# Stage three of a graph-attention and feed-forward kernel: weights loaded earlier, a pair's work in another order

### Which function is being tuned?

```python
def gat_conv(x, src, dst, W, a_src, a_dst, bias):
    h = (x @ W).reshape(n, H, C)
    al_s = jnp.einsum('nhc,hc->nh', h, a_src)
    al_d = jnp.einsum('nhc,hc->nh', h, a_dst)
    e = jax.nn.leaky_relu(al_s[src] + al_d[dst], NEG_SLOPE)
    emax = jax.ops.segment_max(e, dst, num_segments=n)
    w = jnp.exp(e - emax[dst])
    denom = jax.ops.segment_sum(w, dst, num_segments=n)
    out = jax.ops.segment_sum(h[src] * (w / denom[dst])[:, :, None], dst, num_segments=n)
    return out.reshape(n, H * C) + bias

h = jax.nn.relu(gat_conv(layernorm(x), src, dst, W1, a_src1, a_dst1, b1))
h = jax.nn.relu(gat_conv(h, src, dst, W2, a_src2, a_dst2, b2))
x = x + h @ Wfc + bfc

y = layernorm(x)
top_p, _ = jax.lax.top_k(softmax(y @ Wg), 2)
top_p = top_p / jnp.sum(top_p, axis=-1, keepdims=True)
for i in range(2):
    g = gelu(einsum('btd,edf->ebtf', y * top_p[..., i:i + 1], W1f) + b1f, approximate=False)
    out = out + einsum('ebtf,efd->btd', g, W2f) + sum(b2f)
x = x + out
```

### Which lines change?

The connection weights `wfc` get a place of their own and are loaded at the start of stage two; the feed-forward weights take the memory behind them, which stage two uses for its bias rows and its stores, and are loaded at the start of stage three. Their high and low parts are made in the first turn of the loop of stage three. In a turn, the edge chain of the next pair (`turn_masked`, `turn_onehot`, `target_values` and what follows) goes to the head, and the second tile's `feed_out`, `gelu_high`, `gelu_low` and `finish` go to the turn after, where that pair is called `o` (two before `s`); the loop has one turn more. `gate` is split into `gate_top` and the rest, `gate_gelu` into `gate_tanh` and `gelu`. GpSimd does the second tile's `roots` at the head of the next turn. The core of the diff:

```diff
-        f1_raw = only_b.take("f1_raw", [P, KD, 2, FG])
-        f2_raw = only_b.take("f2_raw", [P, KF, D])
-        wfc_raw = Space(nc, only_b.end).take("wfc_raw", [P, KH, D])
+        wfc_raw = only_b.take("wfc_raw", [P, KH, D])
+        feed_raw = Space(nc, only_b.end)
+        f1_raw = feed_raw.take("f1_raw", [P, KD, 2, FG])
+        f2_raw = feed_raw.take("f2_raw", [P, KF, D])
...
# sync: wfc is loaded ahead of stage two's loop, f1, wg and f2 behind it, after
+                sp.dma_start(wfc_raw[:, :, :], wfc.rearrange("(k p) n -> p k n", p=P)).then_inc(wfc_in, 16)
...
+                sp.wait_ge(wc_lo_done, 1)
+                for u in range(2):
+                    x_load(pair_of(0, 1), u)
...
-                sp.dma_start(wfc_raw[:, :, :], wfc.rearrange("(k p) n -> p k n", p=P)).then_inc(wfc_in, 16)
-                sp.wait_ge(wc_lo_done, 3)
...
# gpsimd, stage three
+                    for q in range(PAIRS + 1):
+                        p, s, m = (pair_of(q + i, 1) for i in (-1, 0, 2))
+                        if p and 1 in p.us:
+                            roots(p, 1)
+                        if m:
+                            gather(m, table2, slot_index(m))
+                        if s:
+                            bias_x(s, 0)
...
+                        if s:
+                            roots(s, 0)
...
# tensor, fast_c
-                    pe.wait_ge(wc_hi_done, 3)
-                    pe.wait_ge(wc_lo_done, 3)
-                    pe.wait_ge(c_const, 1)
-                    for q in range(PAIRS + 1):
+                    pe.wait_ge(wc_hi_done, 1)
+                    pe.wait_ge(wc_lo_done, 1)
+                    for q in range(PAIRS + 2):
+                        o, p, s, n = (pair_of(q + i, 1) for i in (-2, -1, 0, 1))
                         if s:
                             connect(s, 0, range(0, 4))
+                        if n:
+                            turn_masked(n, 2 * (q - 1))
+                            turn_onehot(n)
+                        if o and 1 in o.us:
+                            feed_out(o, 1, o.t(0) + 2)
                         if two:
                             aggregate(s, 1)
+                        if n:
+                            target_values(n)
...
                         if p:
                             for u in p.us:
-                                turn_x2(p, u, PAIRS + min(q + 1, PAIRS))
+                                turn_x2(p, u, PAIRS + min(q + 2, PAIRS))
                         if s:
                             connect(s, 0, range(4, KH))
                         if two:
                             turn_mixed(s, 1)
-                        if n:
-                            turn_masked(n, 2 * q)
-                            turn_onehot(n)
                         if p:
                             feed_in(p, 0, p.t(0))
+                        if n:
+                            sum_weights(n)
                         if two:
                             connect(s, 1, range(0, 4))
                         if n:
-                            target_values(n)
+                            aggregate(n, 0)
                         if ptwo:
                             feed_in(p, 1, p.t(0))
-                        if n:
-                            sum_weights(n)
+                        if two:
+                            connect(s, 1, range(4, 6))
                         if p:
                             turn_gelu(p, 0, PAIRS + min(q + 2, PAIRS))
                         if two:
-                            connect(s, 1, range(4, KH))
-                        if n:
-                            aggregate(n, 0)
+                            connect(s, 1, range(6, KH))
+                        if n:
+                            turn_mixed(n, 0)
                         if p:
                             feed_out(p, 0, p.t(0) + len(p.us))
                         if ptwo:
                             turn_gelu(p, 1, PAIRS + min(q + 2, PAIRS))
-                        if n:
-                            turn_mixed(n, 0)
-                        if ptwo:
-                            feed_out(p, 1, p.t(0) + len(p.us))
...
# vector, fast_c: one turn of the loop as it now stands
+                        if o:
+                            finish(o, 0)
+                        if o and 1 in o.us:
+                            gelu_low(o, 1)
+                        if n:
+                            maximum(n)
+                            shifts(n)
+                        if o and 1 in o.us:
+                            finish(o, 1)
+                        if n:
+                            edge_logits(n)
                         if two:
                             mix(s, 1)
...
+                        if m:
+                            match(m)
+                        if n:
+                            scale_low(n)
+                        if p:
+                            gate_top(p, 0)
+                        if n:
+                            sums(n)
                         if p:
                             gate(p, 0)
                         if n:
+                            shares(n)
+                            blend(n, 0)
                         if p:
                             gelu_sum(p, 0)
                         if n:
+                            mix(n, 0)
+                        if q == 0:
+                            feed_weights_low()
+                        if ptwo:
+                            gate_top(p, 1)
                         if p:
                             gelu_low(p, 0)
                         if ptwo:
                             gate(p, 1)
                         if n:
+                            relu_low(n, 0)
                         if ptwo:
                             gelu_sum(p, 1)
                         if two:
                             residual(s, 1)
...
# scalar, fast_c: one turn of the loop as it now stands
+                        if o and 1 in o.us:
+                            gelu_high(o, 1)
+                        if n:
+                            targets(n)
+                            spread(n)
+                        if ptwo:
+                            normalise(p, 1)
+                        if n:
+                            weigh_own(n)
                         if p:
                             for u in p.us:
                                 x2_high(p, u)
+                        if n:
+                            weigh(n)
+                            scale_high(n)
                         if two:
                             relu(s, 1)
+                        if q == 0:
+                            feed_weights_high()
+                        if m:
+                            mask(m)
                         if p:
+                            gate_tanh(p, 0)
...
                         if p:
+                            gelu(p, 0)
+                        if n:
+                            scale_first(n, 0)
+                        if p:
                             gelu_high(p, 0)
                         if ptwo:
+                            gate_tanh(p, 1)
                         if n and 1 in n.us:
                             scale_first(n, 1)
                         if ptwo:
+                            gelu(p, 1)
                         if n:
                             relu(n, 0)
```

More of the change, by code:

```diff
@@ L437, in out_store @@
                     sp.dma_start(out[lo:lo + n, :], outb[u][0:n, :]).then_inc(out_stored[u], 16)
-                for q in range(2):
+                sp.wait_ge(wc_lo_done, 1)
+                for u in range(2):
+                    x_load(pair_of(0, 1), u)
+                for e in range(EX):
+                    sp.dma_start(f1_raw[:, :, e // EH, (e % EH) * DFF:(e % EH + 1) * DFF],
+                                 f1[e].rearrange("(k p) f -> p k f", p=P)).then_inc(f_raw_in, 16)
+                for j in range(2):
+                    sp.dma_start(f1_raw[:, :, j, FH:FG],
+                                 wg[:, j * EH:(j + 1) * EH].rearrange("(k p) e -> p k e", p=P)).then_inc(f_raw_in, 16)
+                sp.dma_start(f2_raw[:, :, :],
+                             f2.rearrange("e f d -> (e f) d").rearrange("(k p) d -> p k d", p=P)).then_inc(f_raw_in, 16)
+                for u in range(2):
+                    x_load(pair_of(1, 1), u)
+                for q in range(PAIRS + 2):
+                    o, s, m = pair_of(q - 2, 1), pair_of(q, 1), pair_of(q + 2, 1)
                     for u in range(2):
-                        x_load(pair_of(q, 1), u)
-                for q in range(PAIRS + 1):
-                    m, p = pair_of(q + 2, 1), pair_of(q - 1, 1)
+                        if o and u in o.us:
+                            out_store(o, u)
+                            if s and u in s.us:
+                                x_load(s, u)
                     if m:
                         load_h(m, table2)
[L446 to L451, removed]
```

(118 more changed lines are left out.)

### What did one profiled run look like?

How to read it: one execution, slowest core, us unless ns; L and a number is a source line. 1 busy time by engine, 2 the same in 40 slices (tenths; PEclk the granted TensorE clock), 3 DMA queues, 4 the chain that set the end, 5 groups by cost and what they waited for, 6 DMA issues and landing times. The chain is left out here.

```text
span 3215.9 us, 49937 instructions
## 1 busy us (share of the span) xinstructions
PE 2860.0 (89%) x17562; PEld 2644.2 (82%) x17563; DVE 2194.1 (68%) x5917; ACT 1340.5 (42%) x2787; POOL 927.8 (29%) x1381
## 2 busy tenths in 40 slices
PE   5899399699999999999999488998998989989987
PEld 5899399599999999999999477777777777777776
DVE  5756275266666666666666377777777877787774
ACT  1222023233333333333333256565565665665653
POOL 1377647210101010101010133433333334333331
PEclk8999799799999999999999699999999999999999
DMA  6444234433333332333231343543544545445431
GB/s 208 136 133 128 60 113 129 158 109 112 106 107 114 112 107 104 116 111 108 103 117 65 124 115 105 140 125 112 139 118 119 146 105 138 126 111 139 120 99 42
DMA packets 153110, 376.25 MB, mean 117 GB/s; under 512 B 37318, under 2 KB 37318, under 8 KB 152847
## 3 DMA queue, kind: packets, MB, share of 16 engines
q1 hardware_dynamic: 87966, 247.71, 22.3%
q0 software_dynamic: 64880, 125.18, 16.3%
HBM read 269.83 MB, written 104.45 MB: 116 GB/s over the span
## 5 line engine op out<-in xcount | busy, mean ns | idle before, releaser
L1719 ACT ACTIVATE hT_hi<-banks 128x512 fp32r<-128x512 f32 x316 | 172.0, 595 | 638.8 <-PE banks L734 638.7
L1389 DVE SCALAR_TENSOR_TENSOR mixed<-banks,small_f,mixed 128x256 f32<-128x256 f32 x632 | 261.6, 476 | 246.5 <-PE banks L725 246.5
L638 PE MATMUL banks<-w_hi,hT_lo 128*128 128x344 f32 x1264 | 328.1, 320 | 0.0
L638 PE MATMUL banks<-w_hi,hT_hi 128*128 128x344 f32 x1264 | 327.0, 320 | 0.0
L638 PE MATMUL banks<-w_lo,hT_hi 128*128 128x344 f32 x1264 | 327.0, 320 | 0.0
L1703 ACT ACTIVATE T<-HG,small_f 128x256 f32<-128x256 f32 x632 | 265.4, 497 | 122.5 <-DVE small_f L1359 119.0
L540 POOL DMA_INDIRECT HG<-table,slot_meta x158 | 158.5, 1003 | 448.5 <-DVE mixed L1381 402.1
L534 POOL DMA_INDIRECT G<-table,slot_meta x80 | 82.7, 1034 | 670.1 <-DVE GS_lo L1343 582.3
L638 PE MATMUL bank<-wfc_hi,hT_hi 128*128 128x512 f32 x632 | 255.8, 405 | 2.7 <-DVE hT_lo L1397 2.0
L1397 DVE SCALAR_TENSOR_TENSOR hT_lo<-banks,hT_hi 128x512 fp32r<-128x512 f32 x316 | 202.1, 681 | 72.0 <-ACT hT_hi L1719 71.9
L638 PE MATMUL bank<-wfc_hi,hT_lo 128*128 128x512 f32 x632 | 248.8, 394 | 0.0
(11 more groups left out here) (244 smaller groups left out, 7847.0 us busy)
## 6 DMA issues: line engine op xcount, KB each, us to landing
HG<-table SPq DMA_DIRECT2D x78, 1032.0 KB
table<-rowa SPq DMA_DIRECT2D x79, 516.0 KB, 3.3
table<-rowb SPq DMA_DIRECT2D x79, 516.0 KB, 3.4
x<-bfc_bc POOLq DMA_DIRECT2D x79, 256.0 KB, 3.7
x<-fb_twice POOLq DMA_DIRECT2D x79, 256.0 KB, 6.6
xa<-in_x SPq DMA_DIRECT2D x39, 512.0 KB, 4.9
x<-in_x SPq DMA_DIRECT2D x78, 256.0 KB, 3.3
out<-outb SPq DMA_DIRECT2D x78, 256.0 KB, 2.2
```

The source lines that it names most:

```text
L638: ins = pe.matmul(o, l[:, k, :], r[:, k, a:z], start=(k == 0 and i == 0), stop=(k == last and i == 2), skip_group_check=True)
L1389: v.scalar_tensor_tensor(mixed[u][:, cols], bank[banks + h // 2][:, (h % 2) * C:(h % 2 + 1) * C], m.rden[:, u, h:h + 1], mixed[u][:, cols] ...
L1719: act.activation(hT[u][0][:, 4 * half:4 * half + 4, :].rearrange("p k n -> p (k n)"), bank[3 + half], ACT.Relu).then_inc(relu_hi, 1)
```

### What were the times without the change?

| what | value |
|---|---|
| median of three runs | 3215.2 us |
| the profiled execution, its own time | 3217.63 us |
| its span | 3215.9 us |
| TensorE busy (matmul) | 2860.0 us, 89% |
| weight load on TensorE | 2644.2 us, 82% |
| VectorE busy | 2194.1 us, 68% |
| ScalarE busy | 1340.5 us, 42% |
| GpSimd busy | 927.8 us, 29% |
| mean granted TensorE clock | 0.968 of full speed |

### Did it help?

The edit cost 5.2% of the run time.

The kernel became slower: 3380.0 us (median of four runs, 3372.59 to 3392.23) against 3214.88 us, a ratio of 1.0516 with a 95% interval of 1.0482 to 1.055. The profiled execution's span is 3376.0 us, 160.1 us more than before.

The account below looks back on a forecast made before the run. The prediction took TensorE to set the pace in stage three, with VectorE having little slack; from 3215 us it took 47 us for the loop and 18 us for its start, giving 3150 us, range 3095 to 3230.

Parts of the forecast that it names:

- 47 us won in the loop: Stage three's loop: 1.2 to 1.3 us less a pair over 39 pairs, about 47 us.
- TensorE sets the time of a pair, with its three waits at the pair's end: Stage three: TensorE busy 359.30 of 400 us, idling some 3.3 us a pair waiting for ffn_v, gsum and gT_lo.
- a pair would take 32.5 us: Stage three's loop after the change: 32.5 us a pair, against about 33.8 before.
- the reordering wins 1.2 to 1.3 us a pair: Stage three: moving work into pair-end waits and dropping the gT_lo wait saves 1.2 to 1.3 us a pair.
- 2 were allowed for: Stage three's new order: TensorE would still idle about 2 us a pair, through new waits.
- the start of stage three wins 18 us: Ahead of stage three: earlier wfc restarts TensorE 20 to 23 us sooner; later weight splitting leaves 18 us net.
- Tanh behind Gelu might need a table load of its own: Stage three, ScalarE: two 1.28 us loads more a pair, about 35 us, kernel near 3245 us; slower overall given 0.26.

### Why was the prediction wrong?

The main cause: in the new order GpSimd issues the transfer that adds the connection bias to x behind three gathers, and the residual of each pair's first tile (VectorE's add of the connection product to x) waits for it, 200.5 us in 37 turns. With that add put ahead of the gathers, and nothing else touched, the changed kernel fell from 3380 to 3194.18 us, and the wait was gone.

The prediction gave 3150 us (3095 to 3230), as 47 us won in the loop and 18 us at its start. Point by point:

- **That TensorE sets the time of a pair, with its three waits at the pair's end** (for the gated product ffn_v, the sum gsum and the low part gT_lo). This fits the kernel before, where the three came to 112.9 us in 1200 us and TensorE was idle for 10% of steady state; as the account of the change it was the step that failed. In the loop it followed TensorE, VectorE and ScalarE and left out GpSimd and its transfers, although the diff moves them too. In a turn before the change the add went out at 2522.10, 4.2 us after the `finish` that freed the buffer (VectorE's last add of a tile, 2517.94), and with the 3.7 us to landing of the median it was there 3.9 us ahead of the residual at 2529.74. In a turn after it the add went out at 2524.18, 6.8 us behind `finish`, took 10.03 us, and was wanted by 2527.8. So it was issued 2.7 us later and took 6.3 us longer, 9.0 us together, while the residual wanted it 1.4 us sooner behind `finish`: 9.0 less the 3.9 us of slack, plus 1.4, are the 6.5 us that VectorE stood still.
- **That a pair would take 32.5 us.** It took 38.36, against 33.65 before (the prediction reckoned with 33.8 for before). Of the 4.7 us more, 3.0 are idle time on TensorE (6.3 us a pair against 3.4, from its busy share of 83.5% against 90.0% in 2100 to 2900 us) and 1.7 are the same products taking longer (32.0 us a pair against 30.3): behind a standstill they ran at about half the clock, as the section on the hardware shows.
- **That the reordering wins 1.2 to 1.3 us a pair.** Mis-sized as well. With the add moved ahead, so that the residual no longer waits for it, a pair took 33.58 us, 0.1 less than before; with the add left out 33.08, 0.6 less. The waits were moved, not removed: with the add moved ahead, TensorE waited 41.1 us for ffn_v, 37.5 for gsum (67 times, not 35) and 28.1 for gT_lo in 1200 us of stage three, 106.7 in all, where before the same three came to 112.9. That is 3.0 us a pair, and 2 were allowed for. GpSimd stayed on the path as well: on the chain of work that ended last it has 7% of the span with the add moved ahead, and 0% in the kernel before.
- **That the start of stage three wins 18 us**, with wfc loaded earlier and the gathered rows as what the restart waits for. This held, as a mechanism too: ahead of the first mask ScalarE waited 11.54 us for a gathered row. The first mask product came at 1811.94 (1812 to 1815 was the estimate), the first connection product at 1827.14 against 1850.80, and the weights' part alone made the kernel before 19.2 us faster.
- **That Tanh behind Gelu might need a table load of its own**, the way named for a slower kernel. It did not: the table loads fell from four a pair to two, and the kernel was slower all the same, by another way.

So the weights' part accounts for nearly all that was won even with the add issued first: 3196.98 us with that part alone, 3194.18 us with the whole change and the add ahead of the gathers; the 95% intervals of the two overlap (0.9927 to 0.996 and 0.991 to 0.9951 of the kernel before). What stays open is how the slow transfer divides between waiting behind the gathers in GpSimd's own queue and sharing the 16 DMA engines with the 1032 KB table load that was issued at 2524.49; no run took these apart. The DMA engines' mean busy share was 0.86 or more in every 2 us of its flight, so that both are possible. In the turn with the 10.03 us add the three gathers landed at 2524.4, 2527.1 and 2531.3 and the add at 2534.2, in the order of issue: 7.1 of the add's 10.03 us had passed before the gather ahead of it was there. The Trainium skill, on its page "DMA: Bandwidth & Descriptors", section "Two DMAs through the same engine are not ordered", says that within one queue of one DMA engine descriptors start in order but are pipelined. The two orders agree with it (7.6 us median to landing behind the gathers, 5.2 ahead of them), without proving that this is all of it.

### What carries over to other kernels?

An engine that mostly issues transfers has a program in order too. When a change shifts its lines, write down for each of its transfers when its data is free, what stands ahead of it in the program, how long it has taken to land so far, and when it is wanted: here 3.9 us of slack (from the issue at 2522.10 to the residual at 2529.74, less 3.7 of transfer) were used up by three gathers, 3.75 us on an engine that was busy 29% of the time, and by a longer transfer behind them. And this loop is tied together by round trips: the new order was to fill three waits on the busiest engine, and with the add out of the way waits of nearly the same total came back (106.7 us against 112.9). Count the waits of the whole turn in the new order, on every engine, before a gain is booked.

### What did the runs show of the hardware?

A standstill of TensorE cost more than its length. In the turn with the 10.03 us add it waited 4.74 us for hT_lo, which VectorE made late (2531.92 to 2536.66). Three stretches of the kernel after that follow each other: start and end, length, busy time of TensorE, of its weight loads, of VectorE, ScalarE and GpSimd, granted clock, DMA share, GB/s.

```profile
2531.50:2538.00 6.50, 1.76 (x8) 1.49 (x7) 3.63 (x9) 0.28 (x1) 2.35 (x6) 0.72 0.93 208
2538.00:2541.50 3.50, 3.50 (x10) 2.70 (x9) 3.40 (x13) 2.55 (x7) 2.12 (x5) 0.54 0.02 3
2541.50:2545.40 3.90, 3.90 (x30) 3.67 (x29) 1.34 (x5) 3.83 (x6) 0.00 (x0) 1.00 0.02 4
```

TensorE is busy for only 1.76 of 6.50 us in the first, is granted 0.54 of full speed in the second although it is busy throughout, which is near the lower of its two levels (1.2 GHz), and has full speed in the third. One connection product of 128x512 takes 0.63 us in the second stretch (timeline, 2538.08) and 0.39 at full speed (2546.10). Before the change, with waits of 1.5 us at most in most turns, steady state was granted 1.00; after it 0.94.

Tanh behind Gelu took no table load. ScalarE's timeline of the kernel after, between the first tile's Gelu and the second's:

```profile
2541.39 1.28 ACT L1852 ACT_TABLE_LOAD   x1
2542.68 1.06 ACT L1852 ACTIVATE ffn_v<-ffn_v 128x1024 f32<-128x1024 f32 x1
...
2548.43 0.20 ACT L1847 ACTIVATE gate_f<-gate_f 128x1 f32<-128x1 f32 x1 [0.41 <-DVE gate_f L1551]
...
2550.59 1.06 ACT L1852 ACTIVATE ffn_v<-ffn_v 128x1024 f32<-128x1024 f32 x1 [0.37 <-DVE ffn_v L1560]
```

One load stands ahead of the first Gelu, and none ahead of Tanh or the second Gelu. The Trainium skill, on its page "ScalarE: Activation LUTs", section "Table sets: the hidden batching unit", advises to batch calls by the set of functions that a table holds; the trace agrees that this saves loads (ScalarE's busy time fell from 1340.5 to 1245.7 us), but no run shows what that is worth by itself: the kernel as a whole became slower.
